# Graph attention: wider edge-mask comparisons on VectorE, and three pieces of its work given to ScalarE

### Which function is being tuned?

```python
Wh_src, Wh_dst = Wh[src], Wh[dst]
attn = (jnp.concatenate([Wh_src, Wh_dst], axis=-1) * a[None]).sum(-1)
attn = jax.nn.leaky_relu(attn, negative_slope=0.2)
attn = attn + edge_feat @ W_e.T
max_v = jax.ops.segment_max(attn, dst, num_segments=N)
exp_v = jnp.exp(attn - max_v[dst])
denom = jax.ops.segment_sum(exp_v, dst, num_segments=N)
alpha = exp_v / (denom[dst] + 1e-09)
agg = jax.ops.segment_sum(alpha[..., None] * Wh_src, dst, num_segments=N)
```

### What does the change do?

Four things change. The masks are built by two tensor-tensor comparisons of 4 tiles (512 columns) each, instead of eight of 128, and hold 1 instead of -BIG outside the window; the factor -BIG moves into the constant `ident4`, and the two uses on ScalarE take scale -1. Tile 4 is weighed on ScalarE (`GV` is 4). The clamp at zero becomes a Relu on ScalarE of the negated difference, ahead of the exponential. The first rounding of the scores (`parts[:, 0]`, event `hi_`) becomes a copy on ScalarE, in its turn ahead of the copy of the transposed parts.

```diff
-        GV = 5
+        GV = 4
...
-                owns(act, "weighed wsd_ sdn_ hot_ hotT_ partsT_ wm_ sc ex aggden mput")
+                owns(act, "e2_ hi_ weighed wsd_ sdn_ hot_ hotT_ partsT_ wm_ sc ex aggden mput")
...
-                        a.activation(hotT[:, r].rearrange("p t e -> p (t e)"), phT[:], ACT.Copy, scale=1.0 / BIG, bias=1.0)\
+                        a.activation(hotT[:, r].rearrange("p t e -> p (t e)"), phT[:], ACT.Copy, scale=-1.0, bias=1.0)\
                             .then_inc(ev["hotT_"].sem, 1)
...
-                        a.activation(hot[:], far[:, r], ACT.Copy, scale=1.0 / BIG, bias=1.0).then_inc(ev["hot_"].sem, 1)
+                        a.activation(hot[:], far[:, r], ACT.Copy, scale=-1.0, bias=1.0).then_inc(ev["hot_"].sem, 1)
...
                     if old:
                         i, r, v = old
+                        ev["e1_"].wait(act, v)
+                        ev["ex"].wait(act, v - 1)
+                        a.activation(e2[:], e1[:], ACT.Relu).then_inc(ev["e2_"].sem, 1)
                         ev["e2_"].wait(act, v)
                         ev["pagg_"].wait(act, v - 2)
-                        a.activation(msg[:, q, :, D:DW], e2[:].rearrange("p (t h) -> p t h", h=H), ACT.Exp).then_inc(ev["ex"].sem, 1)
+                        a.activation(msg[:, q, :, D:DW], e2[:].rearrange("p (t h) -> p t h", h=H), ACT.Exp, scale=-1.0)\
+                            .then_inc(ev["ex"].sem, 1)
...
                     if now:
                         i, r, v = now
+                        ev["attn_"].wait(act, v)
+                        ev["ppT_"].wait(act, v - 1)
+                        a.activation(parts[:, 0], attn[:, r], ACT.Copy).then_inc(ev["hi_"].sem, 1)
                         ev["ppT_"].wait(act, v)
...
-                c(v_.tensor_copy(ident4[:], identf[:].unsqueeze(1).to_broadcast([P, H, P])))
+                c(v_.tensor_scalar(ident4[:], identf[:].unsqueeze(1).to_broadcast([P, H, P]), -BIG, None, ALU.mult))
...
-                            for t in range(t0, t1):
-                                ins = v_.tensor_scalar(far[:, r, t, :], iotab[:], rel[:, r % 2, t:t + 1], -BIG, ALU.not_equal, ALU.mult)
+                            ins = v_.tensor_tensor(far[:, r, t0:t1], iotab[:].unsqueeze(1).to_broadcast([P, t1 - t0, P]),
+                                                   rel[:, r % 2, t0:t1].unsqueeze(2).to_broadcast([P, t1 - t0, P]), ALU.not_equal)
...
-                        v_.tensor_tensor(e1[:], attn[:, r], ms[:], ALU.subtract).then_inc(ev["e1_"].sem, 1)
+                        ev["e2_"].wait(dve, v - 1)
+                        v_.tensor_tensor(e1[:], ms[:], attn[:, r], ALU.subtract).then_inc(ev["e1_"].sem, 1)
...
-                    if old:
-                        ev["e1_"].wait(dve, v)
-                        ev["ex"].wait(dve, v - 1)
-                        v_.tensor_single_scalar(e2[:], e1[:], 0.0, ALU.min).then_inc(ev["e2_"].sem, 1)
...
-                        ev["attn_"].wait(dve, v1)
                         ev["ppT_"].wait(dve, v1 - 1)
-                        v_.tensor_copy(parts[:, 0], attn[:, r1]).then_inc(ev["hi_"].sem, 1)
```

More of the change, by code:

```diff
@@ L1049, in _ @@
                 v_ = nc.vector
-                owns(dve, "rel_ far_ zs_ z_ z2_ attn_ hi_ r1_ mid_ lo_ zred cmax_ mnew dm_ mhi_ mr1_ mmid_ mlo_ ms_ e1_ e2_ "
+                owns(dve, "rel_ far_ zs_ z_ z2_ attn_ r1_ mid_ lo_ zred cmax_ mnew dm_ mhi_ mr1_ mmid_ mlo_ ms_ e1_ "
                           "msg_ num1 num2 den1 den2")
```

### What did one profiled run look like?

One profiled execution on the slowest core, in us unless ns is written; L12 is line 12 of the kernel. 1 busy time (PEld: TensorE's weight loads), 2 busy tenths in 40 slices (PEclk: granted clock), 3 DMA queues, 4 the chain that ended last, 5 costly groups with the idle time before them and its releaser, 6 DMA issues. The chain is left out here.

```text
span 9906.7 us, 155214 instructions
## 1 busy us (share of the span) xinstructions
PE 5764.1 (58%) x41435; PEld 5205.3 (53%) x41747; DVE 5862.9 (59%) x17648; ACT 2459.2 (25%) x7923; POOL 6411.9 (65%) x6773
## 2 busy tenths in 40 slices
PE   5677777777503333333335777777754555555563
PEld 4556555555403333333325777777754555555563
DVE  7899999999872222222247888888873222222226
ACT  2466666666530000000032333333330000000000
POOL 1566666666417777777726777777745777777750
PEclk7899999999756555555557888888876777777765
DMA  5222222222222222222232222222232222222222
GB/s 167 74 49 49 49 49 49 49 49 49 49 67 53 53 53 53 53 53 53 53 86 63 59 59 59 59 59 59 59 83 69 53 53 53 53 53 53 53 51 63
DMA packets 485595, 587.48 MB, mean 59 GB/s; under 512 B 234566, under 2 KB 363334, under 8 KB 485516
## 3 DMA queue, kind: packets, MB, share of 16 engines
q0 software_dynamic: 227776, 500.09, 19.8%
q1 hardware_dynamic: 257740, 86.56, 3.5%
HBM read 520.79 MB, written 65.35 MB: 59 GB/s over the span
## 5 line engine op out<-in xcount | busy, mean ns | idle before, releaser
L464 POOL DMA_INDIRECT s_rows<-table,s_slots x3328 | 3154.1, 948 | 1111.2 <-issue 1009.7
L1299 PE MATMUL s_pagg<-s_hot,s_rows 128*128 128x128 f32 x6656 | 1290.9, 374 | 1366.5 <-DMA s_rows<-table,s_slots 1296.2
L464 POOL DMA_INDIRECT a_rows<-table,a_slots x1664 | 1582.1, 951 | 775.6 <-issue 475.4
L1299 PEld LDWEIGHTS s_pagg<-s_hot,s_rows 128*128 128x128 f32 x6656 | 1237.4, 286 | 1419.2 <-issue 1419.2
L464 POOL DMA_INDIRECT p_rows<-table,p_slots x1664 | 1579.4, 949 | 556.1 <-issue 506.6
L1468 PE MATMUL p_pagg<-p_hot,p_prod 128*128 128x128 f32 (+1 forms) x9984 | 1450.5, 318 | 546.5 <-issue 488.1
L1275 DVE TENSOR_TENSOR sums<-sums,s_pagg 128x128 f32 x416 | 119.9, 288 | 2746.5 <-PE s_pagg L1299 2740.3
L1468 PEld LDWEIGHTS p_pagg<-p_hot,p_prod 128*128 128x128 f32 (+1 forms) x9984 | 1415.7, 221 | 581.5 <-issue 581.5
L1297 PE MATMUL s_pagg<-s_hot,s_ones 128*128 128x128 f32 x3328 | 739.2, 413 | 904.4 <-DMA s_rows<-table,s_slots 753.7
L1297 PEld LDWEIGHTS s_pagg<-s_hot,s_ones 128*128 128x128 f32 x3328 | 688.7, 315 | 937.8 <-issue 769.7
L1073 DVE TENSOR_REDUCE a_tmax<-a_pz 128x4 f32<-128x512 f32 x1664 | 1131.1, 684 | 16.2 <-PE a_pz L885 4.0
(11 more groups left out here) (286 smaller groups left out, 8635.3 us busy)
## 6 DMA issues: line engine op xcount, KB each, us to landing
s_rows<-table,s_slots POOLq DMA_INDIRECT x3328
a_rows<-table,a_slots POOLq DMA_INDIRECT x1664
p_rows<-table,p_slots POOLq DMA_INDIRECT x1664
x<-n_xout SPq DMA_DIRECT2D x42, 448.0 KB
table<-n_hout SPq DMA_DIRECT2D x42, 448.0 KB
t_eft<-in_ef POOLq DMA_DIRECT2D x14, 960.0 KB
shx<-t_fac SPq DMA_DIRECT2D x14, 960.0 KB, 3.9
p_fac<-shx SPq DMA_DIRECT2D x208, 64.0 KB
```

Of the source, the lines that this page charges most:

```text
L464: g.indirect_dma_start(rows[:, r, t, 0:width], None, table, bass.IndirectOffsetOnAxis(slots[:, r * G + t:r * G + t + 1], 0)).then_inc(land ...
L1299: ins = pe.matmul(pagg[:, q, 0, 0:P], rows[:, r, t, :], hot[:, q, t, :], start=(t == 0), stop=(t == G - 1))
```

### How long did it take before?

| | us |
|---|---|
| median of three runs (9910.77 to 9917.23) | 9913.04 |
| the profiled execution | 9908.33 |
| its span in the profile | 9906.7 |
| VectorE busy over the whole span | 5862.9 (59%) |
| ScalarE busy | 2459.2 (25%) |
| TensorE matmul busy | 5764.1 (58%) |
| GpSimd busy | 6411.9 (65%) |
| gathers of attention rows, 8 a visit | x1664 |

### What did the forecast say?

VectorE, busy 653.6 of 700 us, was taken to set the attention stage's pace; 1.9 us of delay less 0.3 saved, net 1.6 us times 208 visits, adds about 330 us, giving 10,240 us, range 10,140 to 10,310.

### Faster or slower?

Change in run time: +3.9%.

| | before | after |
|---|---|---|
| median, us | 9911.91 (4 runs) | 10297.47 (4 runs, 10288.36 to 10309.22) |
| ratio, after to before | | 1.0389, 95% interval 1.0371 to 1.0407 |
| profiled span, us | 9906.7 | 10291.8 |
| VectorE busy | 5862.9 | 5833.8 |
| ScalarE busy | 2459.2 | 2696.2 |

The account below looks back on a forecast made before the run.

Parts of the forecast that it names:

- what stands ahead of the rounding: In ScalarE's program, all the weighing and the copies of the finished sum precede the first rounding, which VectorE awaits before subtracting.
- closed loop: Attention visit: subtraction, difference, clamp, exponential, weighing, rounding, subtraction; the exponential needs the same visit's difference, so nothing hides the wait.
- net 1.6 us a visit: Attention visit: VectorE about 1.9 us later, less 0.3 us of savings inside the loop; over 208 visits about 330 us.
- the length of the weighing: ScalarE: 12 heads take 2.65 us, sixteen need 3.5, so weighing ends near 1512.9, then copies and rounding, 0.5 to 0.6.
- the sign of it: ScalarE in the visit shown: even before the change the aggregate was copied only at 1513.12.
- The prediction's 330 us: Whole attention stage: net loss of 1.6 us a visit times 208 visits.
- 1.9 us later in its visit: VectorE's subtraction of the remainder, at 1511.52 in the visit shown, was to go on near 1513.45.
- a credit of 0.3 us: VectorE, between subtraction and difference: the only savings said to shorten the loop, 0.3 us a visit.
- 0.17 us a visit: VectorE's masks: eight comparisons at 1.53 us a visit become two at about 1.36, saving 0.17.
- 0.13: VectorE's weighing: shrinks by about 0.13 us a visit.
- The price of the two wide comparisons: VectorE's masks: two comparisons of 512 columns at about 1.36 us, scaled from 0.55 us for a 384-column product.
- 9,810 us: Rival: ScalarE reaches the rounding before VectorE needs it, gaining 0.5 us a visit; faster by over 0.2% had chance 0.06.

### Why was the prediction right: VectorE waits for a rounding that queues behind ScalarE's other work?

**The outcome and its cause.** The forecast was a slower kernel at 10,240 us; it took 10,297.5 us against 9,911.9, 3.9% slower. The cause is where the first rounding of the scores stands in ScalarE's program. VectorE needs it to go on with the same visit, but it stands behind the weighing of 16 heads and behind the copies of the finished sum. VectorE waits 1.58 us for it at each visit, where it had no such wait. With the rounding put back on VectorE, and all else of the change kept, the kernel took 9,902.1 us, as fast as before (ratio 0.9998, interval 0.9988 to 1.0007). The rounding moved alone, in the kernel before, gave 10,246.0 us. (Beside the experiments the kernel before took 9,907.7 and 9,905.0 us.)

**It is mainly the order, not the engine and not the amount of work.** The forecast put the loss down to what stands ahead of the rounding, and that holds. With the rounding on ScalarE but behind 8 heads only, the wait was 0.04 us a visit and the kernel took 9,948.8 us, 349 us less than the change, with the same instructions on every engine. The other 47 us, down to the 9,902.1 us with the rounding on VectorE, came back only with the rounding itself.

**The loop that lets nothing hide the wait.** The prediction said that subtraction, difference, clamp, exponential, weighing and rounding form a closed loop, so that a late rounding is never caught up, at a net 1.6 us a visit. The visit grew by 1.85 us. Against the kernel with the rounding on VectorE, waits of 0.04, 0.59 and 1.58 us (behind 8 heads, behind 12, and behind 16 and the copies) made the visit 0.22, 0.70 and 1.90 us longer: the wait is not caught up, and 0.1 to 0.3 us come on top of it that no run explains.

The loop is right, but it is not the only one. In the kernel with the rounding moved alone, with 12 heads, and the clamp on VectorE, the visit still grew by 338 / 208 = 1.6 us. There ScalarE waited 0.91 us a visit for TensorE's sum of another visit, whose copy stands ahead of the rounding. So the rounding waits for the later of two things, the weighing or that sum, and the prediction's account by the length of the weighing alone was incomplete. It mentioned the sign of it and gave it no part in the sum: in the visit that it showed, the copy of the sum started at 1513.12, over a microsecond behind the end of the weighing. That visit was not a typical one either. In the kernel before, ScalarE waited for the sum in 35 of the 126 visits (waiting tile and line, releaser, us in total, times, longest):

```profile
ACT a_agg L1037 <- PE a_pagg L945: 45.2, 35, 2.1
```

Why the sum comes later once the rounding has moved was not tested.

**The size.** The prediction's 330 us were 56 us short. Its sum had two terms: VectorE goes on 1.9 us later in its visit, less a credit of 0.3 us for lighter masks and lighter weighing. The step that failed is the credit. Averaged over the visits from 1,000 to 2,400 us, the way from the difference to the next subtraction of the remainder grew from 3.37 to 5.34 us, by 1.97, about as forecast. The way from the subtraction to the difference, on which the credit should have shown, went from 7.76 to 7.69 us only, 0.07 less. The masks were put at 0.17 us a visit; changed by themselves, they gave 11.6 / 208 = 0.06. The weighing was put at 0.13, and one product did shrink from 549 to 421 ns, but VectorE's next visit began no earlier for it: 1.77 us after the subtraction before, 1.81 after. For the masks, four comparisons of 128 columns passed in 0.66 us from their start to that of the next operation in the kernel before (start, length, engine, line):

```profile
1502.58 0.74 DVE L1080 TENSOR_SCALAR a_far<-a_iotab,a_rel 128x128 bf16<-128x128 bf16 x4
...
1503.24 0.16 DVE L1110 CAST a_mparts<-a_top 128x4 bf16<-128x4 f32 x1
```

and one of 512 columns passed in 0.61 us in the changed kernel:

```profile
1506.29 0.69 DVE L1086 TENSOR_TENSOR a_far<-a_iotab,a_rel 128x512 bf16<-128x512 bf16 x1
...
1506.90 0.16 DVE L1117 CAST a_mparts<-a_top 128x4 bf16<-128x4 f32 x1
```

The operations run into each other and into the small ones between them, and a group's busy time counts those overlaps as its own. The price of the two wide comparisons, 1.36 us, was near the 1.37 us of busy time measured; but it was said to be scaled from the 0.55 us of a product of 384 columns, and in plain proportion that gives 1.46.

TensorE's lower clock was not in the sum either: with the wait, its granted clock fell from 0.95 to 0.86, between its levels of 1.2 and 2.4 GHz, and the matmuls that spread the scores grew from 228 to 252 ns. First before, then after:

```profile
L885 PE MATMUL a_pz<-a_partsT,a_pick 96*128 96x128 bf16 x4028 | 414.8, 228 | 101.2 <-DVE a_tmax L1073 68.6 <-ACT a_partsT L1043 24.7 <-issue 4.2
L885 PE MATMUL a_pz<-a_partsT,a_pick 96*128 96x128 bf16 x3436 | 406.8, 252 | 117.0 <-DVE a_tmax L1080 85.2 <-ACT a_partsT L1050 20.8 <-issue 8.7
```

With the rounding back on VectorE the clock was 0.96 again, so it comes with the wait and not with the rest of the change; what it adds to the loss was not separated. The Trainium skill, page "TensorE: Matmul & The Clock Gate", Part 1, says that the clock gate follows how busy the engine has recently been. The trace agrees: TensorE's busy share fell with the clock, from 76% to 73%.

**What became of the saving.** The prediction named 9,810 us as the time if the rounding came early enough, from 0.5 us a visit saved on VectorE. That figure was too good. With the rounding back on VectorE, and so no wait for it at all, the kernel took 9,902.1 us, and VectorE was busy 10.0 us a visit in place of 10.4. With tile 4's four heads given back to VectorE as well it took 9,879.5 us, the fastest of these kernels, 25 us faster than before where 100 were forecast. So giving ScalarE these heads costs more than it saves. The reading that fits, argued and not shown, is that with 16 heads and the clamp on ScalarE the turn goes at the pace of another chain: the weighing, the copy of the sum, TensorE's transposes of it, the transpose and copy of the score parts, the spreading of the scores. TensorE stood 1.48 us a visit ahead of the transposes of the copied sum with 16 heads, and 0.58 us with 12. The links of that chain were read from the order of the program and not removed one by one, and 47 us between the rounding on VectorE and the rounding behind 8 heads, 0.22 us a visit, are explained only in part: the rounding pushes back the heads behind it by 0.12 us.

### What carries over to other kernels?

In a software pipeline, an operation moved to a less busy engine can cost what stands ahead of it in that engine's program, here 1.6 us a visit, and not its own 0.2 us. Before moving one, find in the timeline when its input is ready, when its result is wanted, and what the new engine is doing in between; then put it there, or leave it. And measure what was saved on the busiest engine from start to start and not by the busy time of a group, and look for a second chain that is nearly as long.

### What did the runs show of the hardware?

- One comparison of 512 columns, a bf16 tensor against an f32 one, takes 686 ns, and one of 128 columns with a scalar operand 272 ns; yet four of the latter pass in 0.66 us, as each starts about 0.16 us after the one ahead of it. Merging four into one saved only 0.05 us. The Trainium skill, page "VectorE: DVE Perf Modes", section "The TRN2 errata", has a formula for the addition of two f32 tensors, (N + 151) / 0.96 ns. At N = 512 it gives 691 ns, and the 686 ns of this comparison, with one operand in bf16, are close to it.
- With a wait of VectorE of 1.2 or 1.6 us in a visit of 13 us TensorE's granted clock was 0.88 or 0.86 in place of 0.95, though TensorE's busy share was still 76% or 73% in place of 76%. With a wait of 0.6 us it was 0.93. Both kernels in which the rounding is back on VectorE had 0.96.
